# Four-layer graph network on one core: first tile of each chunk of the last layer summed by GpSimd

**Profiler page.** One profiled execution on the slowest core, in us unless ns is written; L12 is line 12 of the kernel. 1 busy time (PEld: TensorE's weight loads), 2 busy tenths in 40 slices (PEclk: granted clock), 3 DMA queues, 4 the chain that ended last, 5 costly groups with the idle time before them and its releaser, 6 DMA issues. The chain is left out here.

```text
span 31141.0 us, 504773 instructions
## 1 busy us (share of the span) xinstructions
PE 23982.1 (77%) x109314; PEld 18507.0 (59%) x109315; DVE 24176.2 (78%) x32356; ACT 18214.9 (58%) x66913; POOL 18900.3 (61%) x21358
## 2 busy tenths in 40 slices
PE   0000004887667878989989999999999999999999
PEld 0000002443223774444458888888888888888888
DVE  7700005887888656666679999999999999999999
ACT  0000002554333653333359989988998998998998
POOL 0777773776664006777756656666665665665665
PEclk9999998556999779999989999999999999999999
DMA  2111116885111007787779999999998998999999
GB/s 90 31 29 32 29 29 210 257 258 140 25 25 22 19 15 233 260 246 260 260 245 356 356 332 356 356 345 342 356 356 326 356 356 326 356 356 332 356 356 325
DMA packets 2649695, 7252.58 MB, mean 233 GB/s; under 512 B 1572986, under 2 KB 2063642, under 8 KB 2227516
## 3 DMA queue, kind: packets, MB, share of 16 engines
q1 hardware_dynamic: 1845260, 6330.76, 55.3%
q0 software_dynamic: 694720, 730.46, 10.3%
q10 hardware_dynamic: 109680, 190.99, 1.6%
HBM read 6103.15 MB, written 1147.36 MB: 233 GB/s over the span
## 5 line engine op out<-in xcount | busy, mean ns | idle before, releaser
L1719 POOL DMA_INDIRECT e_got<-round_table,e_index x9696 | 9181.2, 947 | 5341.7 <-ACT e_weight L1769 2600.7
L1890 DVE TENSOR_TENSOR e_weight<-e_weight,e_wide 128x2048 f32<-128x2048 f32 x7272 | 9710.7, 1390 | 187.1 <-DMA e_weight<-edge_weights 104.4
L1820 PE MATMUL e_node<-e_weight,e_hot 128*128 128x256 f32 x38784 | 9017.0, 386 | 119.3 <-DVE e_weight L1890 119.3
L1769 ACT ACTIVATE e_weight<-e_weight,e_got 128x32 f32<-128x32 f32 x38784 | 8452.8, 306 | 133.8 <-DMA e_weight<-edge_weights 133.8
L1820 PEld LDWEIGHTS e_node<-e_weight,e_hot 128*128 128x128 f32 x38784 | 7219.2, 191 | 1012.6 <-issue 122.0
L1820 PE MATMUL e_wide<-e_weight,e_hot 128*128 128x256 f32 x19392 | 4581.0, 379 | 0.0
L1820 PEld LDWEIGHTS e_wide<-e_weight,e_hot 128*128 128x128 f32 x19392 | 3684.5, 190 | 501.0
L752 POOL DMA_INDIRECT g_got<-second_table,g_index x3232 | 3066.4, 949 | 932.3 <-issue 756.5
L695 PE MATMUL t_turned<-ident,t_group 128*32 128x128 f32 x49 | 11.7, 417 | 4141.2 <-POOL t_group L686 4141.2
L1546 PE MATMUL g_weight_ps<-w,g_hidden 128*128 128x512 f32 x6464 | 3037.4, 614 | 173.0 <-DVE g_weight L1587 157.4
L777 ACT ACTIVATE e_hot<-iota,neglo 128x128 f32<-128x128 f32 x9696 | 3064.5, 387 | 13.6 <-DVE e_state L1950 13.6
(11 more groups left out here) (302 smaller groups left out, 30946.9 us busy)
## 6 DMA issues: line engine op xcount, KB each, us to landing
e_weight<-edge_weights SPq DMA_DIRECT2D x2424, 2048.0 KB
edge_weights<-g_weight SPq DMA_DIRECT2D x808, 1024.0 KB
e_got<-round_table,e_index POOLq DMA_INDIRECT x9696
edge_hidden<-h_hidden ACTq DMA_DIRECT2D x404, 256.0 KB, 3.9
g_hidden<-edge_hidden SPq DMA_DIRECT2D x808, 128.0 KB
g_got<-second_table,g_index POOLq DMA_INDIRECT x3232
s_rows<-edge_attr SPq DMA_DIRECT2D x284, 176.0 KB, 2.8
edges_by_src<-pad ACTq DMA_DIRECT2D x16, 2020.0 KB, 34.9
```

The lines of the kernel that those rows point to most:

```text
L1719: g_.indirect_dma_start(got[q][:, u, :], None, k.round_table, bass.IndirectOffsetOnAxis(ap=index[q // 2][:, at:at + 1], axis=0)).then_inc( ...
L1769: half = a_.activation(w, w, ACT.Copy, scale=got[q][:, V - 1, f:f + 1])
L1820: last = t_.matmul(into, hot[q][:, u, :], weight[q][:, u, m * FOLD:(m + 1) * FOLD], start=m == 0, stop=m == 3)
L1890: v.tensor_tensor(w, w, x, ALU.mult).then_inc(done, 1)
```

**Timings so far.**

| | before |
|---|---|
| median of 3 runs | 31139.64 us |
| profiled execution, own time | 31142.76 us |
| its span | 31141.0 us |
| PE busy | 23982.1 us (77%) |
| DVE busy | 24176.2 us (78%) |
| ACT busy | 18214.9 us (58%) |
| POOL busy | 18900.3 us (61%) |
| HBM traffic, mean over the span | 233 GB/s |

**Task.**

```python
out = jax.nn.relu(n_feat @ lin0_w.T + lin0_b)
h = out
eh = jax.nn.relu(e_feat @ en1_w.T + en1_b)
w_e = (eh @ en2_w.T + en2_b).reshape(-1, D, D)      # D = 32
for _ in range(STEPS):                              # STEPS = 6
    msg = jnp.einsum('ei,eio->eo', out[src], w_e)
    agg = jax.ops.segment_sum(msg, dst, num_segments=n_nodes) + conv_bias
    m = jax.nn.relu(agg)
    h = _gru_cell(m, h, gru_wih, gru_whh, gru_bih, gru_bhh)
    out = h
```

**Modification.** GpSimd gets a buffer of its own, `apart_sums`, cleared at the opening of each step. After the gathers of each chunk it adds the message of tile 0 of the chunk two before into it, at the node block that registers give. TensorE's `add_up` starts at tile 1. VectorE's `fold_a` waits until GpSimd has read the message buffer it is to overwrite, and at the end of a step VectorE adds the two sums before the maximum with zero.

```diff
@@ -1664,6 +1664,7 @@
         fresh = [sb(f"e_fresh{h}", [P, G, D]) for h in range(2)]
         apart = [sb(f"e_apart{h}", [P, G, D]) for h in range(2)]
         conv_wide = sb("e_conv_wide", [P, 512 // D, D])
+        apart_sums = sb("e_apart_sums", [P, k.NB, D])
         node_ps, wide_ps = (ctx.enter_context(nc.psum_tensor(f"e_{n}", [P, 1024], F32)) for n in ("node", "wide"))
         sums = ctx.enter_context(nc.psum_tensor("e_sums", [P, 2048], F32))
         landed, base = k.landed_last, 0
@@ -1677,6 +1678,7 @@
         r_ready, r_turned, r_flat, r_done, r_squashed, r_fresh, r_tanh, r_next, r_steps = (
             sem(f"er_{n}") for n in ("ready", "turned", "flat", "done", "squashed", "fresh", "tanh", "next", "steps"))
         passed = sem("e_passed")
+        gathered = sem("e_gathered")
         cleared = sem("e_cleared")
         OPENING = 5
         turned_ps = [node_ps[:, 0:G * P], sums[:, 0:G * P]]
@@ -1706,6 +1708,16 @@
 
             def fill(h, t):
                 g_.tensor_copy(index[h][:, :], k.other[s][:, bass.ds(t, 2 * U)]).then_inc(copied, 1)
+
+            def gather_first(r, i, q):
+
+                n = r * chunks + i * Q + q
+                at = blocks_of(k, pool, s, i * Q + q)
+                pool.wait_ge(folded_a, n + 3)
+                pool.wait_ge(gathered, n + (r + 1))
+                pool.sem_inc(passed, 1)
+                to = apart_sums[:, bass.ds(at[0], 1), :].rearrange("p a f -> p (a f)")
+                g_.tensor_tensor(to, to, msg[q][:, 0, :], ALU.add).then_inc(gathered, 1)
 
             def turn(r, i, opening=False):
                 for q in range(Q):
@@ -1731,6 +1743,12 @@
                             pool.wait_ge(landed[other], done + 16 * U)
                         pool.sem_inc(passed, 1)
                         fill(0, i * (Q * U) + Q * U)
+                    if q >= 2:
+                        gather_first(r, i, q - 2)
+                    elif not opening:
+                        gather_first(r, i - 1, q + Q - 2)
+                    elif q == 0:
+                        g_.memset(apart_sums[:, :, :], 0.0).then_inc(gathered, 1)
 
             with pool.Fori(0, STEPS) as r:
                 pool.wait_ge(halved, r * chunks + Q)
@@ -1740,6 +1758,8 @@
                 turn(r, 0, opening=True)
                 with pool.Fori(1, k.TURNS) as i:
                     turn(r, i)
+                for q in range(Q - 2, Q):
+                    gather_first(r, k.TURNS - 1, q)
                 pool.wait_ge(copied, (r + 1) * (2 * k.TURNS + 1))
 
         @block.scalar
@@ -1838,7 +1858,7 @@
                 pe.wait_ge(folded_a, n + 3)
                 pe.wait_ge(folded_c, n + 2)
                 pe.wait_ge(msg_made, n + (Q + 1))
-                for u in range(U):
+                for u in range(1, U):
                     last = t_.matmul(sums[:, bass.ds(at[u] * D, D)], k.ident[:, :] if u < V else hot[q][:, u, :], msg[q][:, u, :],
                                      start=False, stop=True, skip_group_check=True)
                 last.then_inc(free, 1)
@@ -1897,9 +1917,11 @@
                 dve.wait_ge(reached, r * chunks + i * Q + (q + Q + 1))
                 fold(q, 2, 1, wide_ps[:, 0:FOLD], folded_c)
 
-            def fold_a(r, i, q):
+            def fold_a(r, i, q, late=True):
 
                 dve.wait_ge(reached_a, r * chunks + i * Q + (q + 1))
+                if late:
+                    dve.wait_ge(gathered, r * (chunks + 1) + i * Q + (q - Q + 2))
                 fold(q, 0, 2, node_ps[:, q % 2 * 512:(q % 2 + 1) * 512], folded_a)
 
             def turn(r, i, opening=False):
@@ -1920,7 +1942,7 @@
                     dve.wait_ge(free, n + 1)
                     v.tensor_reduce(msg[q][:, V, :], weight[q][:, V, :].rearrange("p (o i) -> p o i", i=D), AXX, ALU.add).then_inc(msg_made, 1)
                     if q >= 1 or not opening:
-                        fold_a(*past)
+                        fold_a(*past, late=not opening)
 
             v.tensor_copy(state[:, :, D:W], k.H[:, :, :]).then_inc(r_next, 1)
             v.tensor_copy(conv_wide[:, :, :], k.conv_b[:, :].unsqueeze(1).to_broadcast([P, 512 // D, D])).then_inc(r_next, 1)
@@ -1939,8 +1961,11 @@
                 fold_a(r, k.TURNS - 1, Q - 1)
                 dve.wait_ge(free, (r + 1) * chunks + Q)
                 dve.sem_inc(passed, 1)
-                v.tensor_scalar(state[:, :, 0:D], sums[:, 0:k.NB * D].rearrange("p (b f) -> p b f", f=D), 0.0, None, ALU.max).then_inc(r_ready, 1)
-                step = Steps(dve, r_steps, r * (3 * k.NG))
+                dve.wait_ge(gathered, (r + 1) * (chunks + 1))
+                dve.sem_inc(passed, 1)
+                step = Steps(dve, r_steps, r * (3 * k.NG + 1))
+                step(v.tensor_tensor(state[:, :, 0:D], apart_sums[:, :, :], sums[:, 0:k.NB * D].rearrange("p (b f) -> p b f", f=D), ALU.add))
+                v.tensor_scalar(state[:, :, 0:D], state[:, :, 0:D], 0.0, None, ALU.max).then_inc(r_ready, 1)
 
                 def renew(g):
                     at, h = slice(g * G, (g + 1) * G), g % 2
```

**Predicted.** A loop through GpSimd's gathers, landing and VectorE's fold was to bind: 0.8 + 4.7 + 3.4 + 0.3 + 6.1 = 15.3 us per two chunks, +3,800 us over 2424 chunks, plus small step costs: 34,950 us, range 32,900 to 36,600.

**After the run.** New time over old: 1.2141, so slower.

| | before | after |
|---|---|---|
| median | 31153.85 us (8 runs) | 37826.08 us (8 runs, 37768.69 to 37881.48) |
| ratio | | 1.2141, 95% interval 1.2128 to 1.2155 |
| profiled execution, own time | 31142.76 us | 37858.59 us |
| its span | 31141.0 us | 37856.9 us |
| DVE busy | 24176.2 us (78%) | 24190.7 us (64%) |

The change costs 6,670 us, 2.75 us for each of 2424 chunks. The forecast was slower, 34,950 us with a range up to 36,600, so the direction and the loop came out and the size did not.

A forecast was written before the change was run, and what follows sets the result against it.

The forecast's parts named there:

- the direction: Whole kernel: slower by over 0.2% with chance 0.91, within 0.2% 0.04, faster by over 0.2% 0.05.
- the loop: GpSimd's gathers wait for VectorE's fold two chunks back: 15.3 us for two chunks, 7.65 a chunk instead of 6.07.
- Four gathers: On GpSimd, the loop's term for a chunk's four gathers: 3 x 1.25 + 0.94 = 4.7 us.
- copy to VectorE: Loop term from ScalarE's copy of the gathered rows to VectorE's start: 0.3 us.
- VectorE's turn: Loop term on VectorE, from its start on a chunk to the fold's end: 6.1 us.
- Landing: Fourth gather's end to ScalarE's copy: 3.4 us taken, between 1.5 at a quiet opening and 5.9 with weight loads.
- transfers thin out: DMA share, 0.95 before, falls as chunks stretch, so landing is likelier to approach 1.5 us than 5.9.
- Wake, addition and restart: On GpSimd, waking after VectorE's fold, adding and restarting gathers: about 0.8 us, an estimate.
- TensorE's saving: One tile of four off TensorE's additions, about 1.5% or 0.2 us a chunk, soon held by VectorE: gain near nothing.
- The rival named: GpSimd's lead is never used up, so the loop does not bind; 30,670 us if TensorE sets the pace; faster: 0.05.
- Its other half: Rival's second condition: TensorE alone sets the pace, so the time is 30,670 us; faster by over 0.2% had 0.05.
- a quarter of the 6%: Message additions are 6% of the chain; the rival's gain is one tile of four of that, giving 30,670 us.

**Why the prediction was wrong in size.**

The main cause of the outcome, shown: GpSimd's wait for VectorE's fold of the chunk two back, placed ahead of its next gathers. It uses up the lead with which gathers ran, and every two chunks must then pass through fold, gathers, landing (the time from the end of the fourth gather's issue to ScalarE's copy of the rows) and a full VectorE turn one after the other. The kernel before with that wait alone took 37529.4 us against 31130.06; the changed kernel with all its added work and without the wait took 30976.78 us; with the addition three chunks behind it took 31100.03 us.

Point by point:

- That a loop over two chunks closes, and that its length halved is the new chunk time: right. The measured parts sum to 17.7 us, 8.85 a chunk, and 8.83 was measured.
- Four gathers 4.7 us, copy to VectorE 0.3 us, VectorE's turn 6.1 us: right (4.8, 0.3, 6.2).
- Landing, from the fourth gather's end to the copy, 3.4 us: this is the step that failed. It was 5.0 us. The argument was that transfers thin out as chunks stretch. The mean DMA share did fall, from 0.95 to 0.65, and landing stayed within the 4.1 us to 5.9 us that the full pace shows (4.1 is the median with the addition three chunks behind, at nearly the old pace; 5.9 the sample read before the change). The transfers did not thin out where the gathers landed: in the round looked at closely the share was 0.25 while the gathers were issued and 0.96 while they landed, since a load of edge matrices had been issued during the third gather. The same held for all 113 chunks of a stretch of 1000 us: one load was issued among the four gathers of each, and the mean share while their rows landed was 0.85. With a quarter of the weight bytes, landing was 1.7 us and the kernel took 33862.19 us in a single run. The Trainium skill, "DMA: Bandwidth & Descriptors", section "Queues, rings and completion order", has each DMA engine take turns between the queues that have work, a packet at a time; by that, a gather waits behind weight packets whenever a load is in flight, and the run with fewer weight bytes agrees (5.0 to 1.7 us).
- Wake, addition and restart, from the end of VectorE's fold to GpSimd's next gather, 0.8 us: too small, 1.4 us. Wake and restart cost most of it: 1.1 us with the wait alone and no addition.
- Together: 15.3 us forecast, 17.7 measured. The 2.4 us more are 1.2 a chunk, times 2424 is 2,900 us, and 34,950 + 2,900 is 37,850 against 37,826 measured. Landing alone is 1.6 of the 2.4, wake and restart with the addition 0.6.
- That TensorE's saving would be held by VectorE, with a gain near nothing: nearly right, and for a reason that was misread. VectorE's 1999.27 busy us of 2000 hid a wait of 0.09 us a chunk for TensorE. With the saving made and the loop absent (the addition on GpSimd reading a constant, without a wait) the kernel was 153 us faster. The Trainium skill, "Perfetto Trace Analysis", section "Identifying the Most-Contended Engine", ranks engines by occupancy and takes the weight loads' busy share for TensorE; by that VectorE (0.9996) stands over TensorE (1796 of 2000 us, 0.90). The runs agree on the order and not on the last 2%: with VectorE's work unchanged and a quarter of the additions taken off TensorE, a chunk went from 6.08 to 5.98 us.
- The rival named, that GpSimd's lead is never used up: it did not happen. Its other half, that TensorE alone set the pace for a gain of a quarter of the 6%, is refuted as well: a quarter of the 6% is 470 us and 153 were gained, with TensorE 2 us ahead of VectorE and VectorE's own work filling the 5.98 us of a chunk.

The range was too narrow for what the trace before the change held. It gave landings of 1.5 and 5.9 us, and 38,000 us for the latter; a value between them was chosen with no row for it, while the one row read beside weight loads was the long one.

**What to carry to other kernels.**

In this kernel a wait put into the engine that issues transfers cost 21% or nothing; what counted is how far ahead that engine was allowed to run before and after. Follow the new wait round until it comes back to its start, add up the parts, and divide by the number of chunks it spans: 17.7 us over two chunks was 21% slower, over three the loss vanished. Size a landing by the rows taken while the same neighbours are transferring, not by a mean share of DMA: loads that are released by the same loop can come in step with the gathers, as they did here.

**What the runs showed of the hardware.**

- Landing of the last of four 128-row gathers, counted from the end of its issue, was 1.7 us with the weight loads cut to a quarter and 5.0 us with them whole, though the mean DMA share was only 0.65 in that case; it was 0.85 while rows landed.
- An engine with no idle time in the profile can still be waiting: VectorE's turn shrank from 6.08 to 5.98 us when TensorE had less to do, with VectorE's work unchanged.
- TensorE ran the sixteen matmuls of one fold in 3.70 us while it was kept busy, and in 5.95 us after 4.96 us of idle time. Both rows are from the changed kernel:

```profile
30012.48 5.95 PE L1840 MATMUL e_node<-e_weight,e_hot 128*128 128x256 f32 x16 [4.96 <-DVE e_weight L1910]
...
30020.58 3.70 PE L1840 MATMUL e_node<-e_weight,e_hot 128*128 128x256 f32 x16
```

  With the wait alone another such fold took 6.71 us after 3.84 us idle, and VectorE then waited 0.92 us for the next fold. The granted clock was 0.64 from 30012 to 30019 us and 1.00 from 30019 to 30024, that is, part of the first stretch at 1.2 GHz instead of 2.4; over 28000 to 30000 us it was 0.88, against 1.00 from 24000 to 26000 us of the kernel before.
- The slower clock is a small part of the loss. After a fold of TensorE of over 4.5 us VectorE's next turn had a mean of 6.24 us in place of 6.07. Over all chunks the turn's mean is 0.07 us above its median, and times 2424 that is an estimate of 170 us of the 6,670.
